# Router logits in four fp32 column groups, maxima split on GpSimd, and a new order of work on every engine

**Trace summary.** How to read it: one execution, slowest core, us unless ns; L and a number is a source line. 1 busy time by engine, 2 the same in 40 slices (tenths; PEclk the granted TensorE clock), 3 DMA queues, 4 the chain that set the end, 5 groups by cost and what they waited for, 6 DMA issues and landing times.

```text
span 1095.7 us, 33564 instructions
## 1 busy us (share of the span) xinstructions
PE 1015.1 (93%) x10494; PEld 833.1 (76%) x10494; DVE 917.7 (84%) x3635; ACT 717.5 (65%) x1392; POOL 569.5 (52%) x901
## 2 busy tenths in 40 slices
PE   3567999999999999999999999999999999999986
PEld 3456888887878887778888877888887778887764
DVE  5647888998988889988888898988888988888764
ACT  3334677676767776767677667676776767676664
POOL 1355655556556555555565556556655555564310
PEclk8888999999999999999999999999999999999998
DMA  6555555445545554455455444544554455445000
GB/s 174 77 89 88 88 99 78 78 80 89 98 84 84 97 77 72 75 94 93 76 92 93 69 76 79 96 86 78 96 78 76 77 87 96 80 64 78 22 10 20
DMA packets 101452, 88.93 MB, mean 81 GB/s; under 512 B 15880, under 2 KB 101392, under 8 KB 101392
## 3 DMA queue, kind: packets, MB, share of 16 engines
q1 hardware_dynamic: 101392, 88.18, 47.3%
HBM read 28.89 MB, written 8.39 MB: 34 GB/s over the span
## 4 chain that ended last, share of the span: by engine, by line
PE 45%; DVE 40%; issue 10%; ACT 2%; DVEq 1%; DMA 1%; SPq 1%; POOL 0%; POOLq 0%; ACTq 0%
PE bank L501 14%; DVE unused L1040 13%; PE bank L443 12%; DVE mix L1077 9%; PE bank L434 5%; DVE inv_sum L1058 5%; PE bank L489 4%; PE bank L473 3%; DVE max_part L1050 3%; DVE neg_max L1040 2%; PE bank L457 2%; PE bank L425 2%; DVE oT_lo L1083 1%; DVE x2T_lo L959 1%; PE bank L509 1%
## 5 line engine op out<-in xcount | busy, mean ns | idle before, releaser
L1284 POOL TENSOR_SCALAR_AFFINE_SELECT w_nat<-w_nat 128x512 f32<-128x512 f32 x256 | 158.5, 638 | 282.8 <-ACT w_nat L786 282.8
L1040 DVE CUSTOM_DVE_ANT_0 unused<-bank,cst 128x128 f32<-128x128 f32 x1024 | 230.4, 285 | 33.3 <-PE bank L457 31.3
L501 PE MATMUL bank<-ew_hi,x2T_hi 128*128 128x512 f32 x512 | 217.0, 424 | 3.8 <-DVE mix L1077 3.8
L786 ACT ACTIVATE w_nat<-bank 128x512 f32<-128x512 f32 x256 | 142.0, 596 | 103.1 <-PE bank L473 100.7
L803 ACT ACTIVATE bank<-bank 128x512 f32<-128x512 f32 x256 | 144.8, 574 | 96.4 <-PE bank L501 95.5
L501 PE MATMUL bank<-ew_hi,x2T_lo 128*128 128x512 f32 x512 | 202.2, 395 | 0.0
L501 PE MATMUL bank<-ew_lo,x2T_hi 128*128 128x512 f32 x512 | 201.9, 394 | 0.0
L1077 DVE SCALAR_TENSOR_TENSOR mix<-bank,w_tok,mix 128x256 f32<-128x256 f32 x448 | 186.7, 476 | 12.5 <-ACT bank L803 12.3
L501 PEld LDWEIGHTS bank<-ew_hi,x2T_hi 128*128 128x128 f32 x512 | 96.2, 188 | 30.7 <-DVE mix L1077 13.7
L457 PE MATMUL bank<-KS,QS 96*128 96x128 bf16 x1024 | 96.3, 223 | 23.7 <-DVE neg_max L1040 19.0
L1058 DVE RECIPROCAL inv_sum<-bank 128x256 f32<-128x256 f32 x64 | 112.0, 1750 | 2.6 <-PE bank L489 2.6
(11 more groups left out here) (138 smaller groups left out, 2197.0 us busy)
## 6 DMA issues: line engine op xcount, KB each, us to landing
KS<-k_part SPq DMA_DIRECT2D x192, 128.0 KB, 4.6
QS<-q_part SPq DMA_DIRECT2D x192, 128.0 KB, 4.6
x_in<-in_x_dram SPq DMA_DIRECT2D x32, 256.0 KB, 2.9
c_in<-in_ctx_dram SPq DMA_DIRECT2D x32, 256.0 KB, 4.6
x_res<-in_x_dram SPq DMA_DIRECT2D x32, 256.0 KB, 5.2
out_dram<-y SPq DMA_DIRECT2D x32, 256.0 KB, 2.8
w_nat<-in_L_ffn_expert_w_dram SPq DMA_DIRECT2D x8, 256.0 KB, 4.4
QS<-max_row SPq DMA_DIRECT2D x128, 4.0 KB, 1.7
```

What stands on the lines that cost most here:

```text
L501: last = mm(bank[:, :], l, r, start=n == 0, stop=n == len(terms) - 1)
L786: nc.scalar.activation(eT[:, u, :, :], banks[T_BANK[u]][:, :].rearrange("p (g t) -> p g t", g=4), ACT.Exp).then_inc(exp_ready, 1)
L1040: last = v.tensor_tensor_reduce(unused[:, u % 2, g, :], bank[:, g * P:(g + 1) * P], causal, -1.0, 3.4e38, ALU.add, ALU.min, accum_out=neg_ ...
L1284: g.affine_select(eT[:, u, :, :], eT[:, u, :, :], pattern=[[0, 4], [1, P]], compare_op=ALU.is_ge, fill=0.0, base=0, channel_multiplier=-1) ...
```

**Timings so far.**

| | before |
|---|---|
| median of 3 runs | 1100.8 us (1099.34 to 1103.55) |
| profiled execution | 1097.45 us, span 1095.7 us |
| TensorE matmul busy | 1015.1 us (93%) |
| VectorE busy | 917.7 us (84%) |
| ScalarE busy | 717.5 us (65%) |
| GpSimd busy | 569.5 us (52%) |
| chain that ended last | PE 45%, DVE 40%, issue 10% |
| of the chain: L1040 row maxima, L1050 first bf16 part of them | 13%, 3% |
| ScalarE's table loads, L881 and L884 | 82.1 us and 82.1 us, 64 each |

**Computes.**

```python
# 64 sequences of 128 tokens, 256 features, 16 heads of 16, 8 experts
q = (LN(x) @ wq.T + bq) * SCALE;  k = ctx @ wk.T + bk;  v = ctx @ wv.T + bv     # per sequence
scores = where(causal, q @ k.T, -inf)                  # per head, 128 x 128
x = x + tanh(g_xattn) * (softmax(scores) @ v @ wo.T + bo)
t = LN(x)
probs = softmax(t @ gate_w.T)                          # 8 router logits per token
w, idx = top_k(probs, 2)
expert_out = silu(t @ expert_w[e].T + expert_b[e])     # all 8 experts are computed
mixed = sum over the two chosen experts of w * expert_out
out = x + tanh(g_ffn) * (mixed @ combine_w.T)
```

**Patch.** The router's logits are made by four fp32 matmuls, one for each half of the contraction and each of the high and low parts of the input, with 32 weight columns each, into four column groups; after the transpose VectorE adds the four. The gate's weight is no longer split. `split_maxima` moves from VectorE to GpSimd. Every engine has a new order within a step, with other PSUM banks: `times_v(p, 0)` goes from step p+1 to p+2, `add_residual` from the start of step p+3 to the end of step p+2, the last two units of `expert_unit` instead of the last five are left to step p+4, and ScalarE changes its table eight times in a step where it was four. On TensorE a step's pieces before were, by kind of matmul (fp32: transposes, `times_v`; r: float32r; b: bf16): fp32, b, r, b, fp32, b, r, b, fp32, r, b, r, b, r (logits), b, r, b, fp32, b, r, b. They are now b, fp32, b, r, b, r, b, fp32, b, fp32 (logits first), b, r, b, r, b, r.

```diff
-        gw_hi = sb("gw_hi", [P, KC, P], F32R)
-        gw_lo = sb("gw_lo", [P, KC, P], F32R)
+        gw = sb("gw", [P, KC, 32])
+        r_log = sb("r_log", [P, 2, NE])
-        STAGES = 8
+        STAGES = 6
...
-        S_BANK = [1, 0, 1, 0, 1, 1, 1, 1]
-        T_BANK = [2, 0, 0, 1, 2, 1, 0, 1]
-        E_BANK = [2, 6, 5, 6, 2, 5, 6, 5]
+        S_BANK = [1, 0, 2, 1, 1, 0, 1, 0]
+        T_BANK = [0, 1, 0, 1, 1, 0, 1, 2]
+        E_BANK = [5, 2, 6, 5, 2, 6, 5, 6]
...
@@ TensorE, router_logits
-                for n, (l, r) in enumerate(((gw_hi, x2T_hi), (gw_hi, x2T_lo), (gw_lo, x2T_hi))):
-                    for kc in range(KC):
-                        last = mm(banks[LOGITS][:, 0:256], l[:, kc, :], r[:, kc, :, :],
-                                  start=n == 0 and kc == 0, stop=n == 2 and kc == 1)
+                for g, (kc, r) in enumerate(((0, x2T_hi), (1, x2T_hi), (0, x2T_lo), (1, x2T_lo))):
+                    last = mm(banks[LOGITS][32 * g:32 * g + 32, 0:256], gw[:, kc, :], r[:, kc, :, :].bitcast(F32),
+                              start=True, stop=True)
@@ TensorE, the step (only the pieces, in order, without the waits of turn)
+ scores_T(p[2],4) scores_T(p[2],5) times_v(p[2],0) transpose_context(p[0]) times_v(p[2],1)
+ scores_T(p[2],6) scores_T(p[2],7) expert_unit(p[4],6) scores(p[1],0..2) expert_unit(p[4],7)
+ keys(p[0]) scores(p[1],3) times_v(p[2],2) transpose_xn2(p[3]) times_v(p[2],3) scores(p[1],4)
+ transpose_maxima(p[1],0) scores(p[1],5) router_logits(p[3]) transpose_mixture(p[4])
+ transpose_xn(p[0]) transpose_logits(p[3]) scores(p[1],6) scores(p[1],7) expert_unit(p[3],0)
+ queries(p[0]) expert_unit(p[3],1) expert_unit(p[3],2) scores_T(p[1],0) scores_T(p[1],1)
+ transpose_maxima(p[1],1) combination(p[4]) expert_unit(p[3],3) expert_unit(p[3],4) values(p[0])
+ scores_T(p[1],2) scores_T(p[1],3) output_projection(p[2]) expert_unit(p[3],5)
@@ ScalarE, the step (in order)
+ silu(p[4],5) fetch_exp exps(p[2],4) exps(p[2],5) context_hi(p[0]) exps(p[2],6) exps(p[2],7)
+ fetch_silu silu(p[4],6) norm_1(p[0]) norm_2(p[3]) silu(p[4],7) fetch_exp keys_out(p[0])
+ xn2_hi(p[3]) values_out(p[1]) rows_out(p[1],0) logits_out(p[3]) xn_hi(p[0]) router_exp(p[3])
+ fetch_silu mixture_hi(p[4]) silu(p[3],0) queries_out(p[0]) silu(p[3],1) fetch_exp exps(p[1],0)
+ exps(p[1],1) fetch_silu silu(p[3],2) rows_out(p[1],1) attention_hi(p[2]) silu(p[3],3)
+ fetch_exp exps(p[1],2) exps(p[1],3) fetch_silu silu(p[3],4)
@@ VectorE
-                v.tensor_copy(max_part[:, s, 0, :], nm).then_inc(part_step, 1)
...
-                lg = banks[LOGITS][:, 0:256].rearrange("p (s t) -> p s t", s=2)[:, :, 0:NE]
-                v.tensor_reduce(r_max[:], lg, AX_X, ALU.max, negate=True).then_inc(rmax_ready, 1)
+                lg = banks[LOGITS][:, 0:256].rearrange("p (s g e) -> p s e g", s=2, g=4)[:, :, 0:NE, :]
+                v.tensor_reduce(r_log[:], lg, AX_X, ALU.add).then_inc(rlog_ready, 1)
+                dve.wait_ge(rlog_ready, p + 1)
+                v.tensor_reduce(r_max[:], r_log[:], AX_X, ALU.max, negate=True).then_inc(rmax_ready, 1)
@@ GpSimd
+            def split_maxima(p, s):
+                nm = neg_max[:, s].rearrange("p g m a -> p (g m a)")
+                wait_alone(pool, max_ready, 8 * p + 4 * s + 4)
+                wait_alone(pool, row_done, 2 * p - (1 - s))
+                round_to(max_part[:, s, 0, :], nm).then_inc(part_step, 1)
+                pool.wait_ge(part_step, 4 * p + 2 * s + 1)
+                g.tensor_tensor(max_part[:, s, 1, :], nm, max_part[:, s, 0, :], ALU.subtract).then_inc(part_step, 1)
@@ GpSimd, the step (in order)
+ deviation_1(p[0]) mask(p[2],4..7) bias_residual(p[2]) split_maxima(p[1],0) first_keys(p[0])
+ rest_keys(p[0]) count_before(p[3]) split_maxima(p[1],1) first_queries(p[0]) rest_queries(p[0])
+ mask(p[1],0) mask(p[1],1) keep_x1(p[3]) mask(p[1],2) mask(p[1],3) deviation_2(p[2])
```

More of the change, by code:

```diff
@@ L161, in flamingo_block @@
         banks = [ctx.enter_context(nc.psum_tensor(f"bank{i}", [P, 512], F32)) for i in range(8)]
-        STAGES = 8
-        X_T = 4
+        STAGES = 6
+        X_T = 3
         QUERIES = 3
[L165 to L172, removed]
-        S_BANK = [1, 0, 1, 0, 1, 1, 1, 1]
-        T_BANK = [2, 0, 0, 1, 2, 1, 0, 1]
-        E_BANK = [2, 6, 5, 6, 2, 5, 6, 5]
+        C_T = 3
+        KEYS = 3
+        VALUES = 4
+        O_PROJ = 3
+        X2_T = 2
+        LOGITS = 2
+        MIX_T = 4
+        COMB = 4
+        S_BANK = [1, 0, 2, 1, 1, 0, 1, 0]
+        T_BANK = [0, 1, 0, 1, 1, 0, 1, 2]
+        E_BANK = [5, 2, 6, 5, 2, 6, 5, 6]
         O_BANK = [7, 7]
-        ROW_BANK = [4, 4]
-        PREP_BANK = [0, 1, 5, 6, 7]
+        ROW_BANK = [3, 3]
+        PREP_BANK = [0, 1, 2, 5, 6, 7]
         MASK_PE = ()
@@ L255, in flamingo_block @@
         gt_done = sem("gt_done")
+        rlog_ready = sem("rlog_ready")
         rmax_ready = sem("rmax_ready")
@@ L395, in step @@
                 half = halves(r)
[L396 to L405, removed]
-                if on[1]:
[L407 to L410, removed]
+                if on[0]:
+                    load_context(p[0])
+                    load_x(p[0])
+                if on[5]:
+                    store(p[5])
+                if on[2]:
+                    stack_maxima(p[2], 1, half[2])
+                if on[1]:
+                    stack_queries(p[1], half[1])
+                    stack_maxima(p[1], 0, half[1])
+                if on[0]:
+                    stack_keys(p[0], half[0])
+                if on[1]:
+                    load_residual(p[1])
             step(0, 0)
@@ L587, in prepare_experts @@
                 for e in range(NE):
-                    if e >= 5:
-                        pe.wait_ge(ew_lo_ready, e - 4)
-                    prepare(banks[PREP_BANK[e % 5]], 6 + e, ew_transposed)
+                    if e >= 6:
+                        pe.wait_ge(ew_lo_ready, e - 5)
+                    prepare(banks[PREP_BANK[e % 6]], 6 + e, ew_transposed)
                 pe.wait_ge(ew_lo_ready, NE)
@@ L595, in step @@
                 half = halves(r)
+                if on[2]:
+                    turn((exp_ready, p[1] - 1, 8, 4), (exp_ready, p[1] - 1, 8, 2), (max_ready, p[1] - 1, 8, 7),
+                         (max_ready, p[1] - 1, 8, 5), (max_ready, p[1] - 1, 8, 4), (max_ready, p[1] - 1, 8, 1),
+                         (exp_ready, p[2] - 1, 8, 7), (exp_ready, p[2] - 1, 8, 5))
+                    scores_T(p[2], 4, half[2])
+                    turn((exp_ready, p[1] - 1, 8, 3), (exp_ready, p[1] - 1, 8, 1), (max_ready, p[1] - 1, 8, 8),
+                         (max_ready, p[1] - 1, 8, 6), (max_ready, p[1] - 1, 8, 2), (exp_ready, p[2] - 1, 8, 6))
+                    scores_T(p[2], 5, half[2])
+                    turn((o_ready, p[2] - 1, 2, 2), (o_ready, p[2] - 1, 2, 1))
+                    times_v(p[2], 0)
                 if on[0]:
-                    turn((x1_ready, p[2] - 1, 1, 1), (row_ready, p[1] - 1, 2, 2), (rsub_ready, p[3] - 1, 1, 1),
-                         (x2l_ready, p[3] - 1, 1, 1), (row_ready, p[1] - 1, 2, 1), (xTl_ready, p[0] - 1, 1, 1),
+                    turn((x1_ready, p[2] - 1, 1, 1), (row_ready, p[1] - 1, 2, 2), (q32_ready, p[0] - 1, 1, 1),
+                         (xTl_ready, p[0] - 1, 1, 1), (row_ready, p[1] - 1, 2, 1), (k32_ready, p[0] - 1, 1, 1),
                          (cTl_ready, p[0] - 1, 1, 1))
@@ L606, in step @@
+                    scores_T(p[2], 6, half[2])
+                    turn((acc_step, p[3] - 1, 16, 12), (acc_step, p[3] - 1, 16, 4), (rsub_ready, p[3] - 1, 1, 1),
+                         (x2l_ready, p[3] - 1, 1, 1), (max_ready, p[1] - 1, 8, 3), (exp_ready, p[2] - 1, 8, 8))
                     scores_T(p[2], 7, half[2])
                 if on[4]:
-                    turn((acc_step, p[3] - 1, 16, 4), (acc_step, p[4] - 1, 16, 16), (acc_step, p[4] - 1, 16, 8))
-                    expert_unit(p[4], 3)
+                    turn((acc_step, p[3] - 1, 16, 8), (acc_step, p[3] - 1, 16, 4), (acc_step, p[4] - 1, 16, 16))
@@ new lines, in step @@
+                    expert_unit(p[4], 6)
+                if on[1]:
+                    turn((exp_ready, p[2], 8, 7), (exp_ready, p[2], 8, 5), (exp_ready, p[1] - 1, 8, 4),
+                         (exp_ready, p[1] - 1, 8, 2), (max_ready, p[1] - 1, 8, 7), (max_ready, p[1] - 1, 8, 5),
+                         (max_ready, p[1] - 1, 8, 4), (max_ready, p[1] - 1, 8, 1))
+                    scores(p[1], 0, half[1])
+                    turn((exp_ready, p[2], 8, 6), (exp_ready, p[1] - 1, 8, 3), (exp_ready, p[1] - 1, 8, 1),
+                         (max_ready, p[1] - 1, 8, 8), (max_ready, p[1] - 1, 8, 6), (max_ready, p[1] - 1, 8, 2))
+                    scores(p[1], 1, half[1])
+                    turn((exp_ready, p[2], 8, 8), (acc_step, p[3] - 1, 16, 12), (acc_step, p[3] - 1, 16, 4),
+                         (rsub_ready, p[3] - 1, 1, 1), (x2l_ready, p[3] - 1, 1, 1), (max_ready, p[1] - 1, 8, 3))
+                    scores(p[1], 2, half[1])
```

(242 more changed lines are left out.)

140 lines of the change are left out of this document (18 added, 122 removed).

**Effect.** Change in run time: +1.4%.

The changed kernel takes 1116.24 us (median of 4 runs, 1114.84 to 1118.89) against 1100.97 us of the kernel before beside it: a ratio of 1.0145, 95% interval 1.0117 to 1.0172. It is slower, by about 1.5%.

The account below looks back on a forecast made before the run. TensorE was taken to set the pace. Savings of 1.1 us a step (logits, fewer matmul kind changes, shorter waits), 35 us in 32 steps, less 6 us for ScalarE: 1100.8 - 35 + 6, about 1072 us, range 1045 to 1106.

Parts of the forecast that it names:

- what a step's work costs: Whole kernel: 1.1 us saved a step, 35 us in 32 steps, less 0.2 us a step, 6 us, taken back.
- That TensorE sets the pace of a step: Steady part: TensorE busy for 294.68 of 300 us at full clock, VectorE for 266.14, ScalarE for 209.61.
- That a step gets shorter by 0.9 us, net: Each step of about 31.6 us: 1.1 us saved on TensorE, 0.2 us taken back for ScalarE.
- the 29 forecast: Gain over 32 steps: 35 us saved less 6 us taken back, from 1100.8 to about 1072 us.
- the logits: TensorE's logits matmuls, 0.91 us before, would take about 0.22 us and a change of mode: 0.5 to 0.6 us less.
- shorter waits: TensorE idles 0.56 us per step, partly on row maxima; VectorE no longer splitting the maxima would save 0.2 us.
- the fewer changes of matmul kind: On TensorE, five changes to float32r in place of seven, and an fp32 group less: 0.4 us a step saved.
- what ScalarE gave back: ScalarE, no longer free, would at times hold back experts or exponentials: 0.2 us a step, 6 us, lost.
- That ScalarE's four more table loads a step give back 0.2 us: Four loads of 1.28 us raise ScalarE from 22.1 to about 28 of 30.5 us a step; 0.2 us lost.
- The strongest way to a slower kernel: ScalarE can't hide its loads: 2 of 5.1 us come on each step's path, 1130 us; slower in all 0.15.

**Why the prediction was wrong.**

**The step that failed, and the main cause.** The prediction multiplied what a step's work costs by 32 steps and put nothing for the jumps of VectorE's loop; it gave no reason for that. The changed kernel is slower because VectorE stalls for about 3.6 us each time its two-step loop jumps back, 11 times, as its instructions are fetched again. Nothing in the new steps does this: in the built programs the change left fewer VectorE instructions ahead of the loop (925 against 1226), so the loop's code starts elsewhere. Putting 49 already satisfied waits ahead of the loop took the time from 1116.24 to 1077.94 us, 38 us, which is 3.5 us a jump, and VectorE's stall at the jump vanished from the trace. With 80 waits it took 1118.11 us and with 128 it took 1120.94, both with the stall. The other way round, 25 such waits took the old kernel from 1099.56 to 1133.98 us and gave it the stall. In the stalled kernels five 8 KB packets of instructions move in each turn; between 400 and 1000 us the old kernel moved none and the kernel with 49 waits one. So the ScalarE table loads, or a wait of the new order, are not the cause of the loss: they are the same with 49 waits as with 80. The Trainium skill, Runtime: NRT & Kernel Launch, section Instruction fetch mechanics, warns of such a stall when a taken branch's target is outside the window of code held; the traces agree on that, with 3.6 us on VectorE. It gives the pieces as 16 KiB, 256 instructions; here the runs decide for 128, as said below.

**How the stall reached the end.** In the stalled step of the changed kernel VectorE's gap was 3.58 us, TensorE then waited 2.36 us for a bank, and after that idle time its granted clock was 0.57 over the next 4 us, so its matmuls started 0.42 us apart instead of 0.23. That step took 34.18 us; the same step without the stall, in the kernel with 49 waits, takes 30.82 to 30.91. In one turn the clock did not fall after the wait, and the step took 33.04 us: by that one turn, of the 3.4 us that a stall costs some 2.2 are the wait and 1.2 the clock.

**That TensorE sets the pace of a step: right.** In the kernel with 49 waits it is busy for 295.98 of 300 us, and the average step in the loop fell from 31.53 to 30.69 us. Successive starts of `add_residual`, one a step, show it: in the kernel before, two steps take 63.07 us (the rows below), and in the kernel with 49 waits 61.36 us, 586.52 to 647.88.

```profile
593.35 0.69 DVE L1101 TENSOR_TENSOR x<-bank,xb 128x512 f32<-128x512 f32 x1
624.98 0.69 DVE L1101 TENSOR_TENSOR x<-bank,xb 128x512 f32<-128x512 f32 x1
656.42 0.68 DVE L1101 TENSOR_TENSOR x<-bank,xb 128x512 f32<-128x512 f32 x1
```

**That a step gets shorter by 0.9 us, net: right, but its parts were not.** In the loop it is 0.84 us. Over 32 steps that would be 27 us, and the measured gain without the stall is 23 us (1100.84 less 1077.94), less than the 29 forecast, because outside the steady part little was gained: from the first `add_residual` to the ninth, while the pipeline fills, the kernel before took 248.7 us and the kernel with 49 waits 248.1. The term that was mis-sized is the logits: 0.5 to 0.6 us were put, from eight fp32 matmuls of 128 columns in 0.22 us. The rows count each fp32 matmul twice: a step now has two matmuls fewer, four in place of six, and yet the page counts 10558 where it counted 10494, two rows more for each of the 32 steps. The eight were four matmuls, and four of 256 columns need twice the time. The timeline of the changed kernel shows it:

```profile
616.54 0.41 PE L558 MATMUL bank<-x2T_hi,gw 128*32 128x256 f32 x2
616.56 0.41 PE L558 MATMUL bank<-x2T_lo,gw 128*32 128x256 f32 x2
616.76 0.41 PE L558 MATMUL bank<-x2T_hi,gw 128*32 128x256 f32 x2
616.80 0.39 PE L558 MATMUL bank<-x2T_lo,gw 128*32 128x256 f32 x2
617.12 0.65 PE L425 MATMUL bank<-cst,mix 128*128 128x128 f32 x4
```

Four matmuls are eight rows, and they take 616.54 to 617.12, 0.58 us where 0.91 were: 0.33 us less, the same in every step of the loop. For shorter waits 0.2 us were put, and TensorE's idle time fell from 0.56 to 0.41 us a step, 0.15 us. By this reckoning some 0.36 us are left for the fewer changes of matmul kind less what ScalarE gave back, where 0.4 less 0.2 were put; these two were not tried apart. So the net came out by luck in part: the logits brought 0.2 us too little, and the rest made most of it good.

**That ScalarE's four more table loads a step give back 0.2 us: not shown.** They cost ScalarE what was computed. The rows of the changed kernel from 500 to 800 us, busy us and mean ns, show 75 loads where there were 37:

```profile
L879 ACT ACT_TABLE_LOAD x38 | 48.8, 1283 | 0.7
L876 ACT ACT_TABLE_LOAD x37 | 47.5, 1283 | 0.7
```

In the kernel with 49 waits ScalarE is busy for 268.12 of 300 us, 27.4 us a step where about 28 were forecast, and TensorE's only listed wait from 500 to 800 us is 3.7 us for the stacking of the queries, 0.37 us a step. Whether ScalarE's fuller time or the new place of `queries` makes that stacking late is open.

**The strongest way to a slower kernel** was that these loads stand on the path, 1130 us. The time did end on that side, for another reason: with the loads in place and the loop's code moved, the kernel is 1.9% faster than before. The steps' work was forecast as 1072 us and is 1077.94 without the stall; the 38 us above that are what the prediction lacked.

**What to carry to other kernels.**

When a kernel has a hardware loop, look for an idle time at the head of one engine's loop, released by nothing, that comes once a turn, and for instruction packets inside the steady part: here they meant that the code is fetched again at the jump. It depended on where the loop's code starts, and by the count below on its length too, so an edit ahead of it, or in it, can bring or remove some 3.5 us a turn, as 25 added waits did to the kernel before; compare two orders of work only when both are free of it, and try a few dozen satisfied waits ahead of the loop before an order is judged. Here such a move alone was worth 3.4% of the time, more than the whole change.

**What the runs showed of the hardware.**

- VectorE keeps a loop of 353 instructions without fetching in one position (no gap at 49 added waits) and not in others (0, 80, 128 added waits, and two more unrolled steps). The kernels with 0 and 128 have the same gap and the same 46 packets, and the fetches fall at the same places of a turn. With pieces of 256 instructions, two of them held, the loop would stay if it started within the first 160 instructions of a piece, so at most one of the starts with 0 and with 128 could stall; both did. Pieces of 128, of which the body may touch three, fit all seven kernels: with a loop of 353 instructions it must start within the first 32 of a piece, and with the 362 of the kernel before within the first 23. This rule was fitted to six kernels and foretold the seventh, with 49 waits. That a fourth place is taken by a piece fetched ahead fits the five packets a turn, but is an inference.
- With two more steps written out ahead of the loop (STAGES at 8), where by this count the loop's head lies just before a piece's end, there were two stalls a turn, 3.7 and 2.5 us: the kernel took 1147.07 us, 69 us more than the kernel with 49 waits and no stall, 6.9 us for each of its 10 jumps back.
- An idle time of 2.36 us on TensorE was followed by some 3.4 us at the lower clock level in the records, once in nearly every turn; in one turn 2.38 us of idle time were followed by none, and that step was 1.2 us shorter. The kernel without the stall had 1.00 all through its steady part.
- The same `prob` multiplication of 16 columns took 777 ns on VectorE before and 175 ns after at its new place, and the first bf16 part of the maxima took 717 ns on VectorE and 206 ns on GpSimd. What made them slow before was not tried.
